# One scan over two channel tiles, with the first time of each placed apart

## The diff under test

VectorE runs one scan over two channel tiles (512 elements) where it ran two of 256, with 0.0 as the starting value. The decay at the first time of each tile is set to zero once, ahead of everything, and ScalarE's exponentials write the other 255 columns. The state at the first time is made apart: once a half GpSimd multiplies A and the first delta (128x64), ScalarE takes the exponential, GpSimd makes the first input terms (128x64) and the product with the carry (128x64); for every state GpSimd adds the two (128x4) into column 0 of the slot, behind its input tiles, and VectorE's scan waits for that too. The first column of B takes a small way of its own through DRAM. The declarations of the new semaphores are left out here.

```diff
@@ -143,6 +143,7 @@
     assert L % T == 0 and CH >= 5 and DT == 4 and KM == 2 and TB == 2 and FT == 12 and KD == 4
 
     b_scratch = nc.dram_tensor("b_scratch", [NQ, NS, T], F32).ap()
+    b0_scratch = nc.dram_tensor("b0_scratch", [NQ, NS], F32).ap()
 
     with ExitStack() as ctx:
         def sb(name, shape, dt=F32):
@@ -167,6 +168,9 @@
         d_skip = sb("d_skip", [P, NQ, DT])
 
         b_rows = sb("b_rows", [P, NG, T])
+        b_first = sb("b_first", [P, NQ, NS])
+        h_first = sb("h_first", [P, NS, DT])
+        bu_first = sb("bu_first", [P, NS, DT])
         c_cols = sb("c_cols", [P, NQ, TB, NS])
 
         states = sb("states", [P, SLOTS, DT, T])
@@ -215,6 +219,12 @@
         s_x = [sem(f"x_loaded_{q}") for q in range(NQ)]
         s_res = sem("residual_loaded")
         s_b_saved = sem("B_saved")
         s_b_row = [sem(f"B_row_loaded_{g}") for g in range(NG)]
         s_stored = sem("output_stored")
         s_filled = [sem(f"misc_bank_filled_{b}") for b in range(MISC)]
@@ -315,6 +325,7 @@
                 if not early(c, 1):
                     sp.wait_ge(s_dbu, (u - 2) * NS + NS)
                 sp.dma_start(b_scratch[q], dt_sb[R:R + NS, :]).then_inc(s_b_saved, 16)
+                sp.dma_start(b0_scratch[q], dt_sb[R:R + NS, 0]).then_inc(s_b0_saved, 16)
                 sp.wait_ge(s_b_saved, (u + 1) * 16)
 
             def load_b(c, q, s):
@@ -322,6 +333,12 @@
                     sp.wait_ge(s_dbu, (2 * c + q) * NS + s - NG + 1)
                 sp.dma_start(b_rows[:, s % NG, :], b_scratch[q, s, :].partition_broadcast(P)
                              ).then_inc(s_b_row[s % NG], 16)
+
+            def load_first(cn, qn):
+
+                un = 2 * cn + qn
+                sp.wait_ge(s_b0_saved, (un + 1) * 16)
+                sp.dma_start(b_first[:, qn, :], b0_scratch[qn, :].partition_broadcast(P)).then_inc(s_b0, 16)
 
             def half(c, q):
                 parts = parts_of(2 if not isinstance(c, int) else c, q, CH)
@@ -351,7 +368,9 @@
                 if "front" in parts:
                     nxt = (c, 1) if q == 0 else (c + 1, 0)
                     save_b(*nxt)
-                    for s in range(NG):
+                    load_b(*nxt, 0)
+                    load_first(*nxt)
+                    for s in range(1, NG):
                         load_b(*nxt, s)
 
             def step(c):
@@ -549,13 +568,14 @@
 
                     i = u * NS + s
                     if s == 0:
-                        act.wait_ge(s_delta, 2 * (u + 1))
+                        act.wait_ge(s_first, 3 * u + 1)
+                        nc.scalar.activation(h_first[:, :, :], h_first[:, :, :], ACT.Exp).then_inc(s_first_exp, 1)
                     for d in range(DT):
                         at = 2 * (hh * NS + s) + d // 2
                         if d % 2 == 0 and not (early(c, 1) and at < PAIR_BANKS):
 
                             act.wait_ge(s_scan, 2 * i + d // 2 - uses_back(PAIR_BANK, at) + 1)
-                        nc.scalar.activation(dA[:, pair_bank(hh, s, d // 2), d % 2, :], delta[:, hh, d, :], ACT.Exp,
+                        nc.scalar.activation(dA[:, pair_bank(hh, s, d // 2), d % 2, 1:], delta[:, hh, d, 1:], ACT.Exp,
                                              scale=a_neg[:, hh, d, s:s + 1]).then_inc(s_dA, 1)
 
                 def save_carry(uu, q, s):
@@ -604,6 +624,7 @@
                     filled(act, j)
                     if not early(c, 0):
                         act.wait_ge(s_b_saved, 16 * un)
+                        act.wait_ge(s_b0_saved, 16 * un)
                     nc.scalar.copy(dt_sb[:, :], misc[0:R + 2 * NS, j.bank, 0, :]).then_inc(s_freed[j.bank], 1)
 
                 def c_cols_out():
@@ -772,9 +793,31 @@
                         ub, sb_ = 2 * (c - int(at > hh * NS + s)) + at // NS, at % NS
                         pool.wait_ge(s_turned, turned_before(ub, sb_) + TURNED)
                         pool.wait_ge(s_carry, ub * NS + sb_ + 1)
-                    rows = b_rows[:, s % NG, :].unsqueeze(1).broadcast_to([P, DT, T])
-                    nc.gpsimd.tensor_tensor(states[:, slot_of(hh, s), :, :], du[:, hh, :, :], rows, ALU.mult
+                    rows = b_rows[:, s % NG, 1:].unsqueeze(1).broadcast_to([P, DT, T - 1])
+                    nc.gpsimd.tensor_tensor(states[:, slot_of(hh, s), :, 1:], du[:, hh, :, 1:], rows, ALU.mult
                                             ).then_inc(s_dbu, 1)
+                    if s == 0:
+                        first_states()
+                    nc.gpsimd.tensor_tensor(states[:, slot_of(hh, s), :, 0], h_first[:, s, :], bu_first[:, s, :], ALU.add
+                                            ).then_inc(s_placed, 1)
+
+                def first_decay():
+
+                    if not (isinstance(c, int) and c < 0):
+                        pool.wait_ge(s_placed, NS * un)
+                    nc.gpsimd.tensor_tensor(h_first[:, :, :], a_neg[:, qn, :, :].rearrange("p d s -> p s d"),
+                                            delta[:, qn, :, 0].unsqueeze(1).broadcast_to([P, NS, DT]), ALU.mult
+                                            ).then_inc(s_first, 1)
+
+                def first_states():
+                    pool.wait_ge(s_b0, 16 * (u + 1))
+                    nc.gpsimd.tensor_tensor(bu_first[:, :, :], du[:, hh, :, 0].unsqueeze(1).broadcast_to([P, NS, DT]),
+                                            b_first[:, hh, :].unsqueeze(2).broadcast_to([P, NS, DT]), ALU.mult
+                                            ).then_inc(s_first, 1)
+                    pool.wait_ge(s_first_exp, u + 1)
+                    nc.gpsimd.tensor_tensor(h_first[:, :, :], h_first[:, :, :], carry[:, hh, :, :], ALU.mult
+                                            ).then_inc(s_first, 1)
+                    pool.wait_ge(s_first, 3 * u + 3)
 
                 def gate_y():
                     pool.wait_ge(s_used, turned_before(u, 0))
@@ -817,6 +860,8 @@
                             hidden(f, c, GATE_HALF[f])
                     if "front" in parts and s in (14, 15):
                         delta_and_du(s - 14)
+                    if "front" in parts and s == 15:
+                        first_decay()
 
             def step(c):
                 for hh in (0, 1):
@@ -835,6 +880,8 @@
             dve.wait_ge(s_a, 1)
             nc.vector.tensor_scalar(a_neg[:, :, :, :], a_neg[:, :, :, :], -1.0, None, ALU.mult).then_inc(s_prep, 1)
             dve.wait_ge(s_zero, 2)
+            nc.vector.memset(dA[:, :, :, 0], 0.0).then_inc(s_dA0, 1)
+            dve.wait_ge(s_dA0, 1)
 
             def norm_stats(which, cc, src, job):
                 k = 2 * cc + which
@@ -863,17 +910,16 @@
                 u = 2 * c + hh
                 qn = 1 - hh
 
-                def scan(s, d):
+                def scan(s, j2):
+
                     i = u * NS + s
-                    if d % 2 == 0:
-                        dve.wait_ge(s_dA, i * DT + d + 2)
-                    if d == 0:
+                    dve.wait_ge(s_dA, i * DT + 2 * j2 + 2)
+                    if j2 == 0:
                         dve.wait_ge(s_dbu, i + 1)
-                    slot = states[:, slot_of(hh, s), d, :]
-                    last = nc.vector.tensor_tensor_scan(slot, dA[:, pair_bank(hh, s, d // 2), d % 2, :], slot, carry[:, hh, s, d:d + 1],
-                                                        ALU.mult, ALU.add)
-                    if d % 2 == 1:
-                        last.then_inc(s_scan, 1)
+                        dve.wait_ge(s_placed, i + 1)
+                    slot = states[:, slot_of(hh, s), 2 * j2:2 * j2 + 2, :].rearrange("p d t -> p (d t)")
+                    decay = dA[:, pair_bank(hh, s, j2), :, :].rearrange("p d t -> p (d t)")
+                    nc.vector.tensor_tensor_scan(slot, decay, slot, 0.0, ALU.mult, ALU.add).then_inc(s_scan, 1)
 
                 def add_c_h(uu, q, s):
 
@@ -948,12 +994,10 @@
                 for s in range(NS):
                     if "scan" in parts:
                         scan(s, 0)
-                        scan(s, 1)
                     if s == 1 and "fin" in parts:
                         y_skip()
                     if "scan" in parts:
-                        scan(s, 2)
-                        scan(s, 3)
+                        scan(s, 1)
                         if s > 0:
                             add_c_h(u, hh, s - 1)
                     if s == 0 and "fin" in parts:
```

More of the change, by code:

```diff
@@ L217, in mamba_pair_ffn_kernel @@
         s_b_saved = sem("B_saved")
+        s_b0_saved = sem("first_B_saved")
+        s_b0 = sem("first_B_loaded")
+        s_first = sem("first_states_steps")
+        s_dA0 = sem("first_dA_zeroed")
+        s_first_exp = sem("first_dA_ready")
+        s_placed = sem("first_states_placed")
         s_b_row = [sem(f"B_row_loaded_{g}") for g in range(NG)]
```

## What the kernel has to compute

```python
delta = softplus(einsum('blr,dr->bld', dt, dt_w) + dt_b)
dA  = exp(delta[..., None] * A)
dBu = delta[..., None] * Bm[:, :, None, :] * xc[..., None]
def step(h, inp):
    dA_t, dBu_t, C_t = inp
    h = h * dA_t + dBu_t
    return (h, einsum('bds,bs->bd', h, C_t))
...
y = (swapaxes(ys, 0, 1) + xc * Dp) * silu(z)
hidden = concatenate([h1, h2], axis=-1)
x = layernorm(x + hidden)
x = layernorm(x + feed_forward(x))
```

## Baseline

| what | value |
|---|---|
| median of 3 timed runs | 6129.66 us (6129.25 to 6129.75) |
| profiled execution: its time, its span | 6128.05 us, 6126.3 us |
| busy: TensorE, VectorE, ScalarE, GpSimd | 4756.6, 5073.8, 3468.0, 3809.8 us (78%, 83%, 57%, 62%) |
| the chain that ended last, by engine | TensorE 31%, VectorE 29%, issue 15%, ScalarE 13%, GpSimd 9% |
| the chain by line | TensorE misc L371 24%, VectorE states L873 13%, VectorE y_turned L890 7%, TensorE turned L381 7%, ScalarE dA L558 5%, GpSimd states L776 4%, GpSimd tmp L786 2%, GpSimd delta L794 1%, GpSimd du L797 1% |
| idle time of VectorE ahead of the scans L873 | 823.4 us, of which 779.8 us ended by ScalarE's dA L558 |
| idle time of GpSimd ahead of the input tiles L776 | 161.8 us, of which 133.1 us ended by TensorE's turned L381 |
| granted TensorE clock, mean | 0.884 of full speed |

### Its profile

The page is one execution under the profiler, slowest core; times in us unless marked ns, Lnnn a source line. Parts: engine busy times, 40 slices in busy tenths (PEclk is TensorE's granted clock), DMA queues, the critical chain, the costliest instruction groups (busy, mean ns, idle before and its releaser), DMA issues.

```text
span 6126.3 us, 84546 instructions
## 1 busy us (share of the span) xinstructions
PE 4756.6 (78%) x20864; PEld 3513.9 (57%) x20864; DVE 5073.8 (83%) x8007; ACT 3468.0 (57%) x8898; POOL 3809.8 (62%) x2509
## 2 busy tenths in 40 slices
PE   4677877787777778787877777777877777787778
PEld 3455655555555556555565555565555655555655
DVE  6988888888888888888788888888888888888883
ACT  5555555555555555555555555555555555555552
POOL 5675666665666656666656666566666666665662
PEclk6799888898888888888898889888888888899888
DMA  3110111101111101111011111011110111101110
GB/s 115 32 35 23 33 31 33 36 22 33 34 31 34 30 27 34 31 33 37 22 33 34 31 34 30 26 36 29 34 37 22 33 31 34 35 26 30 35 31 12
DMA packets 193159, 201.93 MB, mean 33 GB/s; under 512 B 23648, under 2 KB 173280, under 8 KB 192800
## 3 DMA queue, kind: packets, MB, share of 16 engines
q1 hardware_dynamic: 192800, 198.81, 11.6%
HBM read 180.91 MB, written 17.83 MB: 32 GB/s over the span
## 4 chain that ended last, share of the span: by engine, by line
PE 31%; DVE 29%; issue 15%; ACT 13%; POOL 9%; DVEq 2%; ACTq 0%; POOLq 0%; SPq 0%; DMA 0%
PE misc L371 24%; DVE states L873 13%; DVE y_turned L890 7%; PE turned L381 7%; ACT dA L558 5%; POOL states L776 4%; DVE du L945 4%; POOL tmp L786 2%; ACT xh L640 1%; POOL delta L794 1%; POOL du L797 1%; ACT tmp L624 1%; ACT delta L625 1%; ACT tmp L590 1%; DVE xc L900 1%
## 5 line engine op out<-in xcount | busy, mean ns | idle before, releaser
L873 DVE TENSOR_TENSOR_SCAN states<-dA,carry,states 128x256 f32<-128x256 f32 x4096 | 2738.5, 728 | 823.4 <-ACT dA L558 779.8
L776 POOL TENSOR_TENSOR states<-du,b_rows 128x1024 f32<-128x1024 f32 x1024 | 2427.2, 2382 | 161.8 <-PE turned L381 133.1
L381 PE MATMUL turned<-ident,states 128*128 128x128 f32 x8192 | 1399.1, 312 | 1083.3 <-DVE y_turned L890 982.0
L558 ACT ACTIVATE dA<-delta,a_neg 128x256 f32<-128x256 f32 x4096 | 1726.8, 468 | 575.0 <-DVE states L873 541.7
L381 PEld LDWEIGHTS turned<-ident,states 128*128 128x128 f32 x8192 | 1032.4, 157 | 1578.2 <-DVE y_turned L890 1244.0
L890 DVE SCALAR_TENSOR_TENSOR y_turned<-turned,c_cols,y_turned 128x512 f32<-128x512 f32 x1920 | 1328.8, 733 | 36.6 <-PE turned L381 36.6
L802 POOL TENSOR_TENSOR hid<-th_g,up_f 128x256 f32<-128x256 f32 x384 | 327.8, 854 | 1211.0 <-DVE th_g L921 1211.0
L371 PE MATMUL misc<-xnT,gate_w 128*128 128x256 f32 x3072 | 865.3, 432 | 101.9 <-ACT delta L625 98.7
L673 ACT COPY up_f<-misc 128x256 f32<-128x256 f32 x384 | 142.4, 371 | 1197.3 <-PE misc L371 943.6
L371 PEld LDWEIGHTS misc<-xnT,gate_w 128*128 128x128 f32 x3072 | 651.3, 221 | 207.9 <-issue 101.5
L371 PE MATMUL misc<-xnT,up_w 128*128 128x256 f32 x3072 | 747.6, 387 | 0.0
(11 more groups left out here) (68 smaller groups left out, 4000.4 us busy)
## 6 DMA issues: line engine op xcount, KB each, us to landing
b_rows<-b_scratch SPq DMA_DIRECT2D x1024, 128.0 KB, 3.0
x_in<-xT_dram SPq DMA_DIRECT2D x64, 256.0 KB, 2.8
res<-x_dram SPq DMA_DIRECT2D x32, 512.0 KB, 3.5
out_dram<-xn SPq DMA_DIRECT2D x32, 512.0 KB, 3.0
gate_w<-w_gateT_dram SPq DMA_DIRECT2D x1, 3072.0 KB, 11.3
up_w<-w_upT_dram SPq DMA_DIRECT2D x1, 3072.0 KB, 18.3
down_w<-w_downT_dram SPq DMA_DIRECT2D x1, 3072.0 KB, 26.0
in_w<-in_wT_dram SPq DMA_DIRECT2D x2, 1024.0 KB, 5.2
```

What stands on the lines that cost most here:

```text
L381: last = nc.tensor.transpose(turned[:, b, d * P:(d + 1) * P], states[:, slot_of(q, s), d, b * P:(b + 1) * P], ident[:, :])
L558: nc.scalar.activation(dA[:, pair_bank(hh, s, d // 2), d % 2, :], delta[:, hh, d, :], ACT.Exp, scale=a_neg[:, hh, d, s:s + 1]).then_inc(s_ ...
L776: nc.gpsimd.tensor_tensor(states[:, slot_of(hh, s), :, :], du[:, hh, :, :], rows, ALU.mult).then_inc(s_dbu, 1)
L873: last = nc.vector.tensor_tensor_scan(slot, dA[:, pair_bank(hh, s, d // 2), d % 2, :], slot, carry[:, hh, s, d:d + 1], ALU.mult, ALU.add)
```

## Forecast, written ahead of the run

No single engine was taken to bound the kernel: VectorE paces about half the states, TensorE's bursts the rest, GpSimd the start of each half. 6130 - 125 + 96 gave about 6100 us, range 6025 to 6185 us.

## Timing with the edit

New time over old: 0.9984, so close to no change.

The changed kernel takes 6118.18 us (median of 20 runs, 6116.55 to 6120.39), the kernel before 6128.14 us in the same series; the ratio is 0.9984, with a 95% interval of 0.9977 to 0.9990. That is 10 us less (0.16%), where 29 had been forecast; it lies in the class "within 0.2%", to which the forecast gave 0.14. The profiled execution has a span of 6116.4 us at a mean granted clock of 0.866 (before: 6126.3 us, 0.884).

The account below looks back on a forecast made before the run.

Parts of the forecast that it names:

- 29 had been forecast: Whole kernel: 125 us off the path and 96 us added at the boundaries, from 6130 to about 6100 us.
- the class "within 0.2%": Whole kernel: time nearly unchanged, chance 0.14, beside 0.55 for faster and 0.31 for slower.
- The gain, forecast as 125 us: VectorE's scans: one over 512 saves 0.11 us a pair, 0.23 us a state; about 125 us off the path.
- The fixed cost of a scan: VectorE's scan of 256: two ordinary passes with about 0.10 to 0.13 us fixed; 512 should take 1.21 to 1.24 us.
- The count of eight to nine states: States of each half where VectorE is the pace, so that the shorter scans come off the path.
- The cost at the boundary: Start of each half: three GpSimd operations of 128x64 and two placements precede the second scan, 1.5 us, 96 us in 64 halves.
- two had been counted: Placements ahead of the second scan at the start of a half, about 0.2 us each.
- The forecast's unfavourable case, 6195 us: Smaller fixed part of the scan, only 60 us off; strided small operations and waits cost 2 us a boundary, 128 us.
- hide in its waits elsewhere: GpSimd away from the boundary: its longer lists should hide in its waits; no cost in the sum.
- the states with bursts were put at nothing: States paced by TensorE's matmul bursts, where VectorE waits for dA: the sum holds no term for them.

## Afterwards

### Why the direction was right and the size was not

**The main cause.** One scan over two tiles from a constant start took 143 us off when nothing was added for it and the carry was left out (5984.55 us), and the first states and placements on GpSimd took 134 us back (6118.18 us). Where this happens is read from the intervals between the starts of the scans of one state and the next, in the 25 chunks of the middle, against the kernel before. A chunk gains 4.9 us in the states where VectorE is the pace (5 to 10 and 12 to 14 of the first half, 5 to 9 and 11 to 14 of the second). It loses 2.9 us at the starts of the halves (states 15 and 0 to 4), and 2.0 us in the two states with bursts of TensorE's matmuls: state 11 of the first half went from 11.61 to 12.57 us, state 10 of the second from 8.74 to 9.76. The sum is nothing, 187.73 us before and after; taken for all 32 chunks it is 157 us less, 93 more and 63 more, and the 10 us come from the chunks at the ends.

**The gain, forecast as 125 us from 0.23 us in eight to nine states a half.** The sum was near (143 us by the run with merging alone, 157 by the intervals), but what a scan saves was not: that it came near is partly luck. The fixed cost of a scan had been taken from ordinary operations as 0.10 to 0.13 us; it was 0.05 us (0.608 us for 256 elements and 1.168 us for 512, from a constant). What was overlooked is in the same line of the diff: the starting value is no longer a pointer to the carry. With the pointer a scan of 256 took 0.669 us, with 0.0 it took 0.608 us, so 0.24 of the 0.34 us a state come from the constant. Changing the start alone in the kernel before took 61 us off. The count of eight to nine states was near: in the nine states a half that gained, VectorE stood idle for less than 1 us a chunk, before and after, and they gained 0.27 us each on average.

The slope of the scan, 0.560 us for 256 more elements, is twice the 0.283 us of an ordinary two-input operation. The Trainium skill, "DVE: opcode table, instruction layouts, handler registers and perf-mode slots", section 6, says that the built-in scan runs at half throughput; the traces agree.

**The cost at the boundary, forecast as 1.5 us a half, 96 us.** This was about right in sum: 93 us in the stretches at the start of the halves. The mechanism was only a part of it. The three operations of 128x64 took 1.15 us instead of 1.0, a placement 0.276 us on average instead of 0.2. Against the merging alone these stretches took 2.9 us a chunk more; 1.6 us of it is VectorE's scans waiting longer, 0.7 us its waiting for TensorE's transposes in states 0 to 4 of the first half, where the granted clock was 0.82 for 0.89, and 0.6 us a VectorE operation there (`xc<-th_x,xh`) that took longer. With the placements left out, the first states cost 83 us; with the first states left out, the placements cost 78 us, 1.2 us a half or some four placements, where two had been counted. (The forecast's unfavourable case, 6195 us, comes to 6198 from its own terms; nothing hangs on it.)

**That the cost hangs on the place and not on the number of additions.** The forecast let GpSimd's additions cost at the boundary and hide in its waits elsewhere. A kernel with the first six states of a half scanned as before and the additions made from state 4 on, on the same engine, took 5991.09 us (ratio 0.9772, 0.9759 to 0.9786), 7 us over the merging without any additions. VectorE's merged scans waited for none of its placements there. The runs do not separate the place from the rest: this kernel has fewer additions too, and of the 3.8 us a chunk that it took less than the changed kernel 1.0 us lies at the starts of the halves and 2.0 us in the burst of state 10.

**The step that failed: the states with bursts were put at nothing.** The sum had a gain where VectorE is the pace and a cost at the boundary, and took the states that TensorE's bursts pace as unchanged. They cost 63 us (2.0 us a chunk). This is more than the whole forecast of 29 us, and only the larger gain (157 for 125 us) and the ends of the run kept the sign. In both states VectorE's scans were shorter and its idle time ahead of them, ended by ScalarE's dA, was longer, by 1.3 and 1.4 us a chunk.

In state 10 of the second half it is the granted clock that sets the time. In the changed kernel TensorE stood idle for 1.8 us, transposed one state and then ran eight short matmuls, which in state 9 had the clock granted at 0.50; in state 10 it was granted in full again 6.4 us after the start, and the state took 9.76 us. In the kernel before it came back after 5.5 us on average (8.74 us), with the merging alone after 3.6 (8.28 us). One kernel shows the effect by itself: in the kernel before with only the starting value of the scans changed, the clock came back after 3.3 us in 12 of 25 chunks and after 6.2 us in 13, and state 10 took 8.14 and 9.57 us, for the same 40 matmuls. Issuing the transposes of two states ahead of each burst twice in the changed kernel brought state 10 to 7.42 us and the kernel to 6037.61 us (ratio 0.9844, 0.9825 to 0.9862), though more was computed. The 1.0 us of state 11 was not traced to the clock: on average over that state it was granted at 0.71 before and 0.73 after.

The Trainium skill, "TensorE: Matmul & The Clock Gate", Part 1, says that the clock has two levels and that activity raises it; the granted clock of 0.50 and 1.00 in the traces agrees, and so does its mean over state 9, 0.94 for 0.50, where transposes had been repeated.

**The terms do not add.** Merging the scans brought 82 us in the kernel with the constant start (6066.91 to 5984.55 us) and 6 us in the kernel with the additions (6124.23 to 6118.18 us). Four kernels took the same 187.7 us for a chunk of the middle: the changed one, the one with its scans not merged, and two with additions moved from GpSimd to VectorE and ScalarE (6116.51 and 6124.65 us). What one of them frees in one stretch it loses in another. The clock takes part in that: in the kernel with only the starting value changed, the chunks with the slower burst in state 10 were the shorter ones as a whole (184.6 for 187.5 us). Why the four end at the same length is not shown, and the shares above say where a chunk's time went, not what each operation would cost alone.

**What stays open** is what the change is worth at like clocks. Changed kernel less kernel before was -10 us as they stand, -52 us with few repeated transposes in both, -101 us with more of them. But the repetition moved the lower clock to other stretches too: in the kernel before, few repetitions cost 1.7 us in state 15 of the second half, 54 us over 32 chunks. That is as much as the difference of 52 us itself, so the runs do not settle the size at like clocks.

### What to carry to other kernels

Look at every operand that a diff changes: a constant in place of a pointer gave 0.24 of the 0.34 us of VectorE's time that a state saved, and by itself 61 us. A short operation costs little where its engine idles: with the additions there, and the old form kept in the first six states, the kernel took 5991.09 us for 6118.18, though a part of that came with the clock. A forecast of a few tenths of a per cent in a kernel with bursts of matmuls should carry the spread of the granted clock in its range, here 1.4 us a burst (8.14 and 9.57 us for the same matmuls).

### What the runs showed of the hardware

A scan that starts from a pointer took 0.061 us longer than one that starts from 0.0 (0.669 and 0.608 us for 256 elements).

The same burst of 40 matmuls took 9.70 us at a mean granted clock of 0.67 and 8.30 us at 0.78, with the clock at 0.50 or 1.00 at any one time.

VectorE's operations with two inputs in SBUF are held up while GpSimd works: an operation on 64 elements took 1.54 us beside GpSimd's 2.37 us input tiles, and a scan of 514 elements took 1.864 us with dA in SBUF for 1.168 us for 512 elements with dA in PSUM, and that kernel took 6917.68 us, 790 us more than the kernel before. Within it, scans with no operation of GpSimd beside them took 1.206 us, those wholly beside one 2.14 us. GpSimd's own operation rose from 2.366 to 2.839 us. The Trainium skill, "SBUF — State Buffer", section "Who interferes with whom", says that a VectorE instruction with two SBUF inputs contends with a GpSimd instruction that reads SBUF; both kernels agree with it.
